# One product for each merge: a remainder of the right factor in the free rows of the left one

**Profiler page.** How to read it: one execution, slowest core, us unless ns; L and a number is a source line. 1 busy time by engine, 2 the same in 40 slices (tenths; PEclk the granted TensorE clock), 3 DMA queues, 4 the chain that set the end, 5 groups by cost and what they waited for, 6 DMA issues and landing times.

```text
span 65.2 us, 1372 instructions
## 1 busy us (share of the span) xinstructions
PE 60.4 (93%) x369; PEld 49.8 (76%) x369; DVE 49.8 (76%) x143; ACT 41.9 (64%) x84; POOL 41.6 (64%) x87
## 2 busy tenths in 40 slices
PE   3999998999998999999999999999999999979930
PEld 3847754758845765768899999999999999949910
DVE  1359989799888987968589999529995798669550
ACT  0932899999950049437766969969869579705500
POOL 6991439699907999999502999898885141720000
PEclk9999999999999999999999999999999999999998
DMA  0899999999996000029999998998000000000063
GB/s 0 231 264 308 312 363 395 449 427 415 396 395 214 3 5 10 0 83 405 415 400 407 410 410 274 405 397 329 23 0 0 0 0 0 5 0 10 0 209 113
DMA packets 5399, 13.82 MB, mean 212 GB/s; under 512 B 648, under 2 KB 1680, under 8 KB 5136
## 3 DMA queue, kind: packets, MB, share of 16 engines
q1 hardware_dynamic: 4800, 12.53, 51.4%
q0 software_dynamic: 288, 1.05, 4.3%
q10 hardware_dynamic: 304, 0.16, 1.0%
HBM read 6.79 MB, written 0.52 MB: 112 GB/s over the span
## 4 chain that ended last, share of the span: by engine, by line
PE 64%; ACT 14%; issue 6%; DVE 5%; POOL 3%; POOLq 2%; DVEq 1%; ACTq 0%
PE Z L680 8%; PE S L764 8%; PE Z L684 8%; PE Z L696 7%; PE Y L627 7%; PE Y L721 6%; ACT Z L589 6%; PE Y L724 6%; PE Y L729 6%; ACT h_hi L583 6%; PE Z L792 3%; POOL acc L515 2%; PE Z L801 2%; ACT w_hi L562 2%; POOLq L483 1%
## 5 line engine op out<-in xcount | busy, mean ns | idle before, releaser
L589 ACT ACTIVATE Z<-Z,cols 128x256 f32<-128x256 f32 (+1 forms) x48 | 21.5, 480 | 11.8 <-PE Z L696 11.8
L1118 DVE TENSOR_TENSOR h_lo<-Z,h_hi 128x512 fp32r<-128x512 f32 x28 | 19.1, 686 | 3.6 <-ACT h_hi L583 3.2
L515 POOL TENSOR_TENSOR acc<-acc,part_sum 128x128 f32 (+1 forms) x18 | 7.9, 441 | 9.5 <-DVE part_sum L1145 7.7
L583 ACT ACTIVATE h_hi<-Z 128x512 fp32r<-128x512 f32 x22 | 13.2, 598 | 0.7
L465 POOL TENSOR_TENSOR w_lo<-w,w_hi 128x512 fp32r<-128x512 f32 x9 | 11.3, 1281 | 2.2 <-DVE w_hi L854 2.2
L721 PE MATMUL Y<-h_hi,w_hi 128*128 128x256 f32 (+1 forms) x24 | 8.9, 384 | 0.0
L496 POOL CAST xg<-xs 128x256 fp32r x20 | 7.2, 400 | 1.9 <-issue 1.9
L764 PE MATMUL S<-W,wide 128*128 128x512 f32 x16 | 7.9, 597 | 0.0
L724 PE MATMUL Y<-h_hi,w_lo 128*128 128x256 f32 (+1 forms) x24 | 7.3, 318 | 0.0
L729 PE MATMUL Y<-h_lo,w_hi 128*128 128x256 f32 (+1 forms) x24 | 6.6, 328 | 0.1
L680 PE MATMUL Z<-xg,w_hi 128*128 128x256 f32 x16 | 5.8, 364 | 0.2 <-POOL xg L496 0.2
(11 more groups left out here) (189 smaller groups left out, 150.1 us busy)
## 6 DMA issues: line engine op xcount, KB each, us to landing
w<-in_w SPq DMA_DIRECT2D x10, 256.0 KB, 5.4
W<-in_W SPq DMA_DIRECT2D x2, 1024.0 KB, 9.6
spare<-w_hi SPq DMA_DIRECT2D x4, 512.0 KB, 3.8
spare<-w_lo SPq DMA_DIRECT2D x4, 512.0 KB, 4.4
w_hi<-in_w POOLq DMA_DIRECT2D x2, 512.0 KB, 8.7
spare_end<-w_hi SPq DMA_DIRECT2D x2, 512.0 KB, 4.8
spare_end<-w_lo SPq DMA_DIRECT2D x2, 512.0 KB, 4.9
xT<-in_xT SPq DMA_DIRECT2D x2, 256.0 KB, 3.7
```

The source lines that it names most:

```text
L583: nc.scalar.activation(h_hi[:, i % NH, :], Z[i % NZ][:], ACT.Copy).then_inc(hi_act, 1)
L589: nc.scalar.activation(z, z, ACT.Gelu_apprx_tanh, bias=bias).then_inc(h_ok, 1)
L1118: nc.vector.tensor_tensor(h_lo[:, s, :], Z[i % NZ][:], h_hi[:, s, :].bitcast(F32), ALU.subtract).then_inc(lo_ok, 1)
```

**Starting point.**

| | before |
|---|---|
| median of the runs | 66.72 us (66.69 to 67.24) |
| the profiled execution | 67.0 us, its span 65.2 us |
| TensorE busy | 60.4 us (93%) |
| VectorE busy | 49.8 us (76%) |
| ScalarE busy | 41.9 us (64%) |
| GpSimd busy | 41.6 us (64%) |
| chain that ended last, TensorE's share | 64% |
| left<-lr_hi, two transfers of 64 KB, issued 36.36 to 38.83 us | 3.8 us to landing |
| weights of the first four copied experts, issued | 27.78 to 36.25 us |
| first product into spread on GpSimd begins | 38.75 us |
| TensorE's granted clock, 28 to 58 us | 1.00 |

**Computes.**

```python
out = sum over e of w_be[:, e] * mask[e] * (gelu(x @ ew1[e] + eb1[e]) @ ew2[e] + eb2[e])
x = x + out + gelu(x @ sw1 + sb1) @ sw2 + sb2
# low-rank layer
h = gelu(layernorm(cond) @ W1 + bias1)
w = h @ W2 + bias2
a1, b1, a2, b2 = [t.reshape(B, D, R) for t in split(w, 4)]     # B = 8, D = 128, R = 8
u = einsum('btd,bdr->btr', x, a2)
mid = gelu(einsum('btd,dl->btl', x, base_down) + einsum('btr,blr->btl', u, b2))
v = einsum('blr,btl->btr', b1, mid)
x = x + x + einsum('btl,kl->btk', mid, base_up) + einsum('bkr,btr->btk', a1, v)
```

**Change tried.** The rows that hold one half's factors use 64 of 128 partitions in a merge. Now the other half's first 32 rows hold the rounded left factor again, and in `right` the remainder of the right factor, so that one product sums all the parts. The rows are brought across partitions by transfers: two for left and two for right (32 KB each). GpSimd spreads `right` separately for each half. SyncE issues these transfers behind the third copied expert instead of the fourth. VectorE makes `right` and the remainders in place of lr_hi for all four factors.

```diff
-        lr_hi = sb("lr_hi", [128, Q, D], F32R)
+        lr_hi = sb("lr_hi", [128, 2, D], F32R)
         lr_lo = sb("lr_lo", [128, 2, D])
-        left = sb("left", [128, HALVES, 2, 2, D], F32R)
+        left = sb("left", [128, HALVES, 2, D], F32R)
+        right = sb("right", [128, HALVES, 2, D], F32R)
...
+        def first_rows(hf):
+
+            return slice(hf * 64, hf * 64 + HALF_ROWS)
+
+        def half_rows(hf):
+            return slice(hf * 64, hf * 64 + 2 * HALF_ROWS)
...
-            for n in range(SPARE - 2):
+            for n in range(SPARE - 3):
                 copy_spare(n)
             sp.wait_ge(left_zero, 1)
             sp.wait_ge(lr_hi_ok, 1)
             for hf in range(HALVES):
-                r0 = slice(hf * 64, hf * 64 + HALF_ROWS)
-                sp.dma_start(left[r0, hf].bitcast(F32),
-                             lr_hi[r0, 1:3, :].bitcast(F32).unsqueeze(1).broadcast_to([HALF_ROWS, 2, 2, D])
-                             ).then_inc(left_in, 16)
-            for n in range(SPARE - 2, SPARE):
+                sp.dma_start(left[first_rows(1 - hf), hf].bitcast(F32),
+                             lr_hi[first_rows(hf)].bitcast(F32)).then_inc(left_in, 16)
+            sp.wait_ge(right_zero, 1)
+            sp.wait_ge(lr_lo_ok, HALVES)
+            for hf in range(HALVES):
+                sp.dma_start(right[first_rows(1 - hf), hf].bitcast(F32), lr_lo[first_rows(hf)]).then_inc(right_in, 16)
+            for n in range(SPARE - 3, SPARE):
                 copy_spare(n)
...
             pool.memset(left[:].bitcast(F32), 0.0).then_inc(left_zero, 1)
+            pool.memset(right[:].bitcast(F32), 0.0).then_inc(right_zero, 1)
             add_tile(0)
             token_weights()
             gather(6)
-            pool.wait_ge(lr_hi_ok, 1)
-            for kind, q in ((0, 3), (1, 0)):
-                for part in range(2):
-                    src = lr_hi[:, q, :].bitcast(F32)
-                    if part == 1:
-                        pool.wait_ge(lr_lo_ok, 1)
-                        src = lr_lo[:, q // 3, :]
-                    pool.tensor_tensor(spread[:, kind, part], src.unsqueeze(1).broadcast_to([128, HB, D]),
+            pool.wait_ge(right_ok, HALVES)
+            pool.wait_ge(right_in, 16 * HALVES)
+            for kind in range(2):
+                for hf in range(HALVES):
+                    pool.tensor_tensor(spread[:, kind, hf],
+                                       right[:, hf, 1 - kind, :].bitcast(F32).unsqueeze(1).broadcast_to([128, HB, D]),
                                        own.unsqueeze(2).broadcast_to([128, HB, D]),
                                        ALU.mult).then_inc(spread_ok, 1)
                 add_tile(1 + kind)
...
                 if m == 0:
-                    pe.wait_ge(left_ok, HALVES)
+                    pe.wait_ge(left_ok, 2 * HALVES)
                     pe.wait_ge(left_in, 16 * HALVES)
-                pe.wait_ge(spread_ok, 2 * (kind + 1))
+                pe.wait_ge(spread_ok, m + 1)
...
-                hi, lo = (spread[:, kind, part].rearrange("p b n -> p (b n)") for part in range(2))
-                pe.matmul(MERGES[m][:], left[:, hf, 0, 1 - kind, :], hi, start=True, stop=False)
-                pe.matmul(MERGES[m][:], left[:, hf, 1, 1 - kind, :], lo, start=False, stop=True).then_inc(merge_ok, 1)
+                pe.matmul(MERGES[m][:], left[:, hf, 1 - kind, :], spread[:, kind, hf].rearrange("p b n -> p (b n)"),
+                          start=True, stop=True).then_inc(merge_ok, 1)
...
             def adaptive_split():
+
                 dve.wait_ge(lr_ok, 1)
-                nc.vector.tensor_copy(lr_hi[:], lr).then_inc(lr_hi_ok, 1)
-                dve.wait_ge(lr_hi_ok, 1)
-                nc.vector.tensor_tensor(lr_lo[:], lr[:, 0:4:3, :], lr_hi[:, 0:4:3, :].bitcast(F32),
-                                        ALU.subtract).then_inc(lr_lo_ok, 1)
+                nc.vector.tensor_copy(lr_hi[:], lr[:, 1:3, :]).then_inc(lr_hi_ok, 1)
+                dve.wait_ge(right_zero, 1)
+                for hf in range(HALVES):
+                    nc.vector.tensor_copy(right[half_rows(hf), hf],
+                                          lr[half_rows(hf), 0:4:3, :]).then_inc(right_ok, 1)
+
+            def adaptive_rest():
+
+                dve.wait_ge(right_ok, HALVES)
+                for hf in range(HALVES):
+                    r0 = first_rows(hf)
+                    nc.vector.tensor_tensor(lr_lo[r0], lr[r0, 0:4:3, :], right[r0, hf].bitcast(F32),
+                                            ALU.subtract).then_inc(lr_lo_ok, 1)
 
             def adaptive_left():
                 dve.wait_ge(lr_hi_ok, 1)
                 dve.wait_ge(left_zero, 1)
                 for hf in range(HALVES):
+                    r0 = first_rows(hf)
                     r1 = slice(hf * 64 + HALF_ROWS, hf * 64 + 2 * HALF_ROWS)
-                    nc.vector.tensor_tensor(left[r1, hf, 0], lr[r1, 1:3, :], lr_hi[r1, 1:3, :].bitcast(F32),
+                    nc.vector.tensor_copy(left[r0, hf], lr[r0, 1:3, :]).then_inc(left_ok, 1)
+                    nc.vector.tensor_tensor(left[r1, hf], lr[r1, 1:3, :], lr_hi[r1].bitcast(F32),
                                             ALU.subtract).then_inc(left_ok, 1)
...
-                    11: [adaptive_out], 12: [copy_slots, adaptive_split], 13: [adaptive_left],
+                    11: [adaptive_out], 12: [copy_slots, adaptive_split, adaptive_rest],
+                    13: [adaptive_left],
```

More of the change, by code:

```diff
@@ L313, in moe_lowrank_kernel @@
         left_zero = sem("left_zero")
+        right_zero = sem("right_zero")
+        right_ok = sem("right_ok")
+        right_in = sem("right_in")
         left_ok = sem("left_ok")
@@ L780, in merge @@
                 else:
-                    pe.wait_ge(lr_lo_ok, 1)
-                hi, lo = (spread[:, kind, part].rearrange("p b n -> p (b n)") for part in range(2))
-                pe.matmul(MERGES[m][:], left[:, hf, 0, 1 - kind, :], hi, start=True, stop=False)
-                pe.matmul(MERGES[m][:], left[:, hf, 1, 1 - kind, :], lo, start=False, stop=True).then_inc(merge_ok, 1)
+                    pe.wait_ge(lr_lo_ok, HALVES)
+                pe.matmul(MERGES[m][:], left[:, hf, 1 - kind, :], spread[:, kind, hf].rearrange("p b n -> p (b n)"),
+                          start=True, stop=True).then_inc(merge_ok, 1)
             def mid_product(n):
```

**Outcome.** The edit cost 2.2% of the run time.

| | before | changed |
|---|---|---|
| median of the runs | 66.71 us | 68.46 us |
| ratio, 95% interval | | 1.0225 (1.019 to 1.0259) |
| the profiled execution | 67.0 us, span 65.2 | 68.29 us, span 66.5 |
| TensorE busy | 60.4 us (93%) | 59.5 us (90%) |
| VectorE busy | 49.8 us | 51.1 us |

The account below looks back on a forecast made before the run. TensorE's stream of products was taken to bound the kernel from about 28 to 54 us. 66.7 us + 0.9 of VectorE's lag - 0.23 for the merge = 67.4, with small-operation overhead 67.5 us; range 66.7 to 68.1 us.

Parts of the forecast that it names:

- TensorE's stream bounds, and the merge gives 0.23 us: TensorE, about 28 to 54 us: its products bound; only the first merge stands there, one product less gains 0.23 us.
- VectorE's surplus of 1.6 us: VectorE, busy 32.9 to 41.3 us: more small operations on the factors and on left, some 0.8 us more in each place.
- What TensorE waits for at chunk 14: Chunk 14: its remainder on VectorE would end near 39.7 us, its product waits at 39.49: a stall of about 0.3 us.
- Lag won back before chunk 18: VectorE before chunk 18: idle time wins back 0.7 us, so tile 3's weighing and TensorE's product come 0.9 us later.
- GpSimd's lateness of 1.0 us: GpSimd: awaiting four transfers, spread starts near 39.8 us, not 38.8; tile 7's copy is 0.8 us late, hidden.
- The copied weights of the experts, moved behind the transfers, still land in time: Expert transfers moved by the change: they still land in time, with no cost added to the sum.

**Why the prediction was wrong: the direction and the engine were right, the size of the wait was half.**

**Main cause.** The kernel became 1.5 us slower (ratio 1.0225, interval 1.019 to 1.0259) because VectorE got some 2.0 us more of small operations on the low-rank factors, in a stretch in which it had no idle time, and so weighed tiles 0 and 1 late; TensorE, whose stream of products bounds the kernel, cannot open tiles 2 and 3 before that, as they sum Y in the same banks of PSUM. With that surplus nearly all taken away, and the transfers and the single product kept, the kernel took 66.95 us beside 66.84 for the one before (ratio 0.9994, interval 0.9966 to 1.0021); with four unused operations of the same sort added to the kernel before, and nothing else changed, it took 68.36 us (1.021, interval 1.0156 to 1.0265). The sum by the trace is 0.39 + 1.22 + 0.33 us of waits at the opening products of chunks 12, 14 and 18, less the 0.17 that was there already, less 0.23 for the product saved in the first merge: 1.54 us. Of this, 0.16 us at chunk 18 comes not from the surplus but from a gap in which VectorE loads run-time values before it weighs tile 3, 1.44 us in this execution and 1.28 in that of before.

**TensorE's stream bounds, and the merge gives 0.23 us: right by the trace, and too small to measure.** In the changed kernel the first merge is one product of 0.23 us in the chain of waits instead of two. With the second products left out of the kernel before, it took 66.73 us beside 66.84 (ratio 0.998, interval 0.9952 to 1.0008).

**VectorE's surplus of 1.6 us: mis-sized, it was 2.0.** The prediction took nine small operations at 0.42 us, "a little less where they overlap", and allowed 0.8 us more in each of two places. The five operations of the first place took 2.1 us against 1.05 for the two they replaced, and the four on left 1.8 against 0.9. They hardly overlapped: only the second of the nine began before the first had ended (33.66 against 33.75 us); in each place every other one began some 0.03 us after the end of the one before it. A copy of 32, 64 or 128 rows by 256 costs 0.40 to 0.43 us alike, so cutting one operation into two of fewer rows doubled its price. The Trainium skill, "VectorE: DVE Perf Modes", section on the TRN2 errata, gives for a source in PSUM 120 cycles and, at the plain rate, one for each element of the free dimension at 0.96 GHz, that is an estimate of 0.39 us for 256 and 0.66 for 512; the trace has 0.41 and 0.68 and agrees to 0.02 us, and in both only the free dimension counts.

**What TensorE waits for at chunk 14: the step that failed.** The prediction compared chunk 14's remainder with the product that uses it, and foresaw a wait of 0.3 us (its own numbers, an end at 39.7 for a product at 39.49, give 0.2). But chunk 14 opens a tile, and its first product also waits until the weighing of tile 1 has freed the bank of Y. That wait ends last: before the change the weighing ended at 38.42 us for an opening at 39.02; after it, it ended at 39.98, the opening was due at 39.10, and the next product began at 40.44. This alone was 1.22 us: 0.88 of lateness and 0.34 that pass between such an end and the product. The opening of chunk 12, 0.39 us, waits in the same way for the weighing of tile 0, and was not in the sum at all. With the two weighings moved ahead of the operations on the factors both waits went, and the kernel stood at a ratio of 1.0136 instead of 1.0225; there TensorE waited 1.30 us for chunk 14's remainder, so the predicted kind of wait exists, but in the changed kernel a longer one hides it.

**Lag won back before chunk 18: failed as a consequence.** The prediction let VectorE regain 0.7 us of idle time there, so that only 0.9 us of lag would be left at the weighing of tile 3. The idle time was VectorE waiting for ScalarE, and ScalarE follows TensorE: since TensorE had itself been held up, 0.54 of the 0.72 us of idle time remained. The weighing of tile 3 ended at 45.96 instead of 44.50 us, and TensorE's stream moved there by the same 1.46 us, not by 0.9. A lag that had gone through TensorE was not won back from the engines that TensorE feeds.

**GpSimd's lateness of 1.0 us: the size near, the cause wrong.** GpSimd was to begin to spread 1.0 us later because it had to wait for the four transfers. They landed by 38.5 us, and GpSimd began to spread at 39.53 instead of 38.75, without idle time, late because the weighing of tile 0 was. The delay was hidden, as foreseen. That it lies close beneath the other was shown with VectorE's two copies into left taken out: the wait at chunk 14 fell to 0.45 us, but 0.21 us at tile 7's copy came forward. That run's time, 68.12 us, is 0.7 us above what was expected of it, and a part of that, slower transfers of the output at the end, has no explanation here.

**The copied weights of the experts, moved behind the transfers, still land in time: right.** No wait of TensorE between 28 and 62 us of the changed kernel is one for a transfer. The transfers themselves needed their new place: behind the third expert they landed one microsecond before GpSimd asked for them, but with them behind the fourth, as in the kernel before, GpSimd waited 1.67 us for them and the kernel took 69.48 us in one run. With nearly all of VectorE's surplus taken away GpSimd was earlier, and that microsecond shrank to some 0.1 us.

**What to carry to other kernels.**

Before work is moved from the bounding engine to a helper, list every product of the bounding engine that waits for the helper (the operand it reads and the bank or buffer that must be freed for it, above all where a tile opens), and reckon with the one that will be missed by most; at chunk 14 that was a weighing with 0.6 us of slack, of which 0.34 were already needed, and not a remainder with 1.4. Count a helper's operations and not their rows: here, splitting a 128-row operation over halves cost as much as doing it twice. And do not book idle time as slack if it is a wait for the engine that you are about to delay.

**What was unexpected of the hardware.**

In these traces a product that waits for another engine begins a nearly fixed time after that engine's end, and so it waits even when the other engine is a little early. From the end of the weighing on VectorE to the next unhindered product it took 0.46 us each time: 39.98 to 40.44 and 45.96 to 46.42 in the changed kernel, and 40.05 to 40.51 with the unused operations added to the kernel before. Of this the first product's usual share is 0.12, so some 0.34 us lie between the weighing's end and the start that the product would have had unhindered. At chunk 12 of the changed kernel the weighing ended 0.04 us after the opening was due at 35.90, and the wait was 0.39. At chunk 18 of the kernel before it ended at 44.50, 0.17 us before the opening was due at 44.67, and the wait was still 0.17 (next product at 44.96); with VectorE's surplus taken away it ended 0.24 us early (44.31 for 44.55), and the wait was 0.11. GpSimd's copies behave alike: with the surplus taken away 0.44 us passed from the end of tile 7's copy, 45.31, to the second product of chunk 22, 45.75. Slack of less than some 0.34 us was therefore no slack. What the time is spent on, these traces do not show.
